# Second attention: the normed state is split into two f16 parts first and transposed by DMA; new engine orders

### What does this kernel compute?

```python
h = jnp.maximum(_layernorm(x, axis=-1), 0.0)
x = x + _L0_gnn_ref(h, adj, ...)     # attention, 8 heads
h = jnp.maximum(_layernorm(x, axis=-1), 0.0)
x = x + _L1_gnn_ref(h, adj, W, a)    # attention, 1 head
h = jnp.maximum(_layernorm(x, axis=-1), 0.0)
x = x + _L2_gnn_ref(h, adj, ...)     # GIN, two-layer MLP
h = jnp.maximum(_layernorm(x, axis=-1), 0.0)
x = x + _L3_gnn_ref(h, adj, ...)     # gated graph network, 5 GRU layers

def _L1_gnn_ref(x, adj_matrix, W, a):
    h = jnp.einsum('bni,io->bno', x, W)
    src, dst = h @ a[:128, 0], h @ a[128:, 0]
    e = src[:, :, None] + dst[:, None, :]
    e = jnp.where(e >= 0, e, 0.2 * e)
    attention = softmax(jnp.where(adj_matrix > 0, e, -9e15), axis=2)
    return jnp.einsum('bij,bjd->bid', attention, h)
```

### What was edited?

The relu and the split into high and low f16 parts are done on the normed state in SBUF as it lies (steps HS and HR, into single buffers `h1_hi_t` and `h1_lo_t`). The sync engine then issues a transposing DMA for each part into `hT_hi_t[1]` and `hT_lo_t[1]`. HS is done by VectorE for groups 0 to 2 and by ScalarE for group 3. The steps HT:1,g leave TensorE, ScalarE and VectorE. The lists of steps of TensorE, ScalarE, VectorE and GpSimd are replaced as a whole, with other PSUM banks; some steps change engines. Two pairs of semaphores are joined into one each. The diff, with the lists cut to their parts around the second attention:

```diff
 "tensor":
-        U:5@5,0 S:7@6,7 PT:4@2,4 PT:5@5,1 U:6@3,2 S:8@4,5 U:7@6,2 HT:0,3@7 HT:1,0@0 O:4@1 O:5@4 V1:0@0 D1:0@3 PT:6@2,0
...
-        O:11@1 H:0@4,2 HT:1,1@1 U:14@3,4 Y:0@2 D1:1@1 V1:1@2 PT:12@0,1 PT:13@3,2 S:15@4,5 HT:1,2@1 O:12@3 PT1:1@2
-        U:15@0,4 HT3:0@5 O1:1@2 D1:2@1 AG:0@5 O:13@6 GH:0@7 V1:2@3 GR:0@5 GU:0@1 GI:0@5 PT:14@0,2 Z:1@7 PT:15@5,6
-        PT1:2@0 O:14@2 O1:2@3 H:1@5,4 O:15@6 T:1@7 Y:1@4 AG:1@5 GH:1@7 GR:1@6 Z:2@5 HT:1,3@7 GI:1@6 GU:1@4 D1:3@7
...
+        U:5@0,4 U:6@3,7 PT:5@5,1 O:4@2 PW:4@7 S:9@5,6 U:7@1,4 HT:0,3@3 O:5@2 PT:6@1,5 U:8@2,7 KQ:3@3 S:10@5,6 O:6@2 PT:7@0,1
+        U:9@7,5 D1:0@4 V1:0@6 S:11@2,3 PT:8@7,4 O:7@5 U:10@0,1 PT1:0@2 S:12@3,4 O:8@7 S:13@1,2 O1:0@5 PT:9@4,0 U:11@6,3
...
+        V1:1@7 O:12@2 U:15@5,0 S:15@2,3 PT1:1@6 HT3:0@5 PT:13@4,1 O1:1@6 D1:2@7 AG:0@2 V1:2@1 O:13@3 GH:0@4 GI:0@7 GR:0@6
+        PT:14@5,4 PT1:2@3 GU:0@6 O1:2@1 PT:15@0,3 Z:1@5 O:14@4 O:15@6 H:1@1,6 T:1@7 GH:1@2 Y:1@4 AG:1@0 Z:2@7 GR:1@3 GU:1@0
+        GI:1@4 H:2@3,7 D1:3@1 V1:3@7 Y:2@4 HT3:1@2 PT1:3@5 AG:2@7 O1:3@4 GR:2@6 GH:2@5 T:3@1 GU:2@6 GI:2@4 GH:3@3 AG:3@7 Z:3@1
...
 "vector":
+        U:5,0 U:5,1 PT:5,0 E:6 U:6,1 PT:5,1 X1:0 SM:8 LN:1,0 O:4 U:7,0 PW:4 S:9 O:5 HT:0,3 PT:6,1 PT:6,0 E:7 SM:9 HS:0 LK:9
+        HR:0 S:10 KQ:3 U:7,1 E:8 U:9,0 PT:7,1 SM:10 PT:7,0 O:6 D1:0 E:9 S:11 E:10 O:7 PT:8,1 SM:11 PT:8,0 U:10,1 E1:0 S:12 O:8
...
+        AL:2 O:11 HS:1 AE:2 E:13 HR:1 X1:2 AL:3 LN:1,2 Y:0 LN:3,0 PL:2 D1:1 HS:2 HR:2 O:12 LA:3,0 E1:1 E:14 U:14,0 NM:14,1
...
+        HW:0 O:14 O:15 X1:3 LN:1,3 LA:1,3 AG:1 HR:3 Y:1 Z:2 LN:3,1 GM:1 GI:1 D1:3 ZD:1 N:1 E1:3 Y:2 I:1 HW:1 AG:2 O1:3 LN:2,3
...
+    "sync": """
+        HT:1,0 HT:1,1 HT:1,2 HT:1,3
     """,
...
+                for st in sync_order:
+                    g = st[2]
+                    if g >= 2:
+                        sp.wait_ge(*e_ready.at(g - 2))
+                        sp.wait_ge(*v_ready.at(g - 2))
+                    for src, dst, made, done in ((h1_hi_t, hT_hi_t[1], h1_hi, hT_hi[1]),
+                                                 (h1_lo_t, hT_lo_t[1], h1_lo, hT_lo[1])):
+                        sp.wait_ge(*made.at(g))
+                        sp.dma_start_transpose(four(dst[:, g % 2, :]), src[:, :]).then_inc(done.sem, 16)
...
                         pe.wait_ge(*src_dst_lo_ready.at(0))
+                        pe.wait_ge(*hT_hi[1].at(g))
                         pe.wait_ge(*hT_lo[1].at(g))
...
+                    elif kind == "HS":        # ScalarE, group 3
+                        g = st[1]
+                        act.wait_ge(*h_normed[1].at(g))
+                        if g >= 1:
+                            act.wait_ge(*hT_hi[1].at(g - 1))
+                        a.activation(h1_hi_t[:, :], hn[1][:, 0, :], ACT.Relu).then_inc(h1_hi.sem("scalar"), 1)
...
-                            pool.wait_ge(*(hT_ready[1] if n == 1 else h3T_ready).at(g - RHN[n]))
+                            pool.wait_ge(*(h1_lo if n == 1 else h3T_ready).at(g - RHN[n]))
...
+                    elif kind == "HS":        # VectorE, groups 0 to 2
+                        g = st[1]
+                        dve.wait_ge(*h_normed[1].at(g))
+                        if g >= 1:
+                            dve.wait_ge(*hT_hi[1].at(g - 1))
+                        v.tensor_scalar(h1_hi_t[:, :], hn[1][:, 0, :], 0.0, None, ALU.max)\
+                            .then_inc(h1_hi.sem("vector"), 1)
+                    elif kind == "HR":
+                        g = st[1]
+                        dve.wait_ge(*h1_hi.at(g))
+                        if g >= 1:
+                            dve.wait_ge(*hT_lo[1].at(g - 1))
+                        v.scalar_tensor_tensor(h1_lo_t[:, :], hn[1][:, 0, :], 0.0, h1_hi_t[:, :],
+                                               ALU.max, ALU.subtract).then_inc(h1_lo.sem, 1)
```

More of the change, by code:

```diff
@@ L111 @@
     "tensor": """
-        PH:0@0 PH:1@1 PH:2@0 PQ:0@2 HT:0,0@1 PB@0 PQ:1 PG:0@3 PG:1@4 KQ:0@2 PO@5 U:0@4,2 S:0@0,1 HT:0,1@3 PS@4 S:1@6,7 PW:0@2
-        PW:1@5 PW:2@0 U:1@1,6 U:2@7,1 S:2@6,7 S:3@2,3 KQ:1@4 ADJ:0@6 HT:0,2@7 U:3@2,3 PW:3@1 PT:0@6,4 KQ:2@7 S:4@5,6
-        O:0@0 PT:1@1,4 S:5@5,6 PT:2@0,1 O:1@4 PW:4@2 S:6@0,1 PT:3@5,4 ADJ:1@6 ADJ:2@7 O:2@5 ADJ:3@0 O:3@1 U:4@4,1
-        U:5@5,0 S:7@6,7 PT:4@2,4 PT:5@5,1 U:6@3,2 S:8@4,5 U:7@6,2 HT:0,3@7 HT:1,0@0 O:4@1 O:5@4 V1:0@0 D1:0@3 PT:6@2,0
-        S:9@4,5 S:10@6,7 KQ:3@3 U:8@1,0 O:6@2 PT:7@4,5 S:11@6,7 PT1:0@2 O:7@4 O1:0@5 U:9@2,3 PT:8@6,5 S:12@0,1
@@ L117 @@
-        U:10@2,3 U:11@4,6 O:8@5 PT:9@7,3 S:13@0,1 PT:10@5,7 O:9@2 O:10@7 S:14@2,3 U:12@5,7 Z:0@4 PT:11@0,1 U:13@6,0
-        O:11@1 H:0@4,2 HT:1,1@1 U:14@3,4 Y:0@2 D1:1@1 V1:1@2 PT:12@0,1 PT:13@3,2 S:15@4,5 HT:1,2@1 O:12@3 PT1:1@2
-        U:15@0,4 HT3:0@5 O1:1@2 D1:2@1 AG:0@5 O:13@6 GH:0@7 V1:2@3 GR:0@5 GU:0@1 GI:0@5 PT:14@0,2 Z:1@7 PT:15@5,6
-        PT1:2@0 O:14@2 O1:2@3 H:1@5,4 O:15@6 T:1@7 Y:1@4 AG:1@5 GH:1@7 GR:1@6 Z:2@5 HT:1,3@7 GI:1@6 GU:1@4 D1:3@7
-        H:2@6,5 V1:3@7 HT3:1@6 Y:2@5 PT1:3@4 AG:2@2 O1:3@4 GR:2@3 T:3@2 GH:2@4 GH:3@7 AG:3@6 GI:2@5 GU:2@3 GR:3@4
@@ L122 @@
[L122 to L126, removed]
@@ L127 @@
-        GU:14@3 GH:15@6 GR:15@4 GU:15@2 GI:15@3 GR:16@6 GI:16@7 T:17@3 GH:16@6 GH:17@2 AG:17@4 XT:0@3 GU:16@6 GU:17@7
-        T:18@6 GR:17@4 AG:18@5 GI:17@6 T:19@4 GH:18@0 GR:18@2 AG:19@1 GU:18@7 GI:18@6 AG:20@1 GH:19@0 GR:19@7 GR:20@6
-        GH:20@1 GI:19@7 GI:20@2 GU:19@6 GU:20@3 XT:1@2 PH:3@7 XT:2@3 XT:3@2 XT:4@7
+        PH:0@3 PH:1@5 PH:2@6 PB@1 PQ:0@6 HT:0,0@0 PQ:1 PG:0@7 KQ:0@0 PG:1@3 PO@5 S:0@6,7 HT:0,1@2 U:0@3,4 S:1@5,6 PS@4 S:2@2,3
+        PW:0@7 KQ:1@0 ADJ:0@6 U:1@5,1 ADJ:1@4 U:2@5,6 ADJ:2@3 S:3@4,5 ADJ:3@7 PT:0@3,1 PW:1@0 U:3@3,2 O:0@6 HT:0,2@0 PT:1@1,5
@@ new lines @@
+        PW:2@6 S:4@0,1 O:1@5 KQ:2@7 PT:2@3,0 S:5@1,2 PT:3@5,6 S:6@3,4 O:2@0 PW:3@5 S:7@1,2 U:4@6,4 O:3@5 PT:4@7,3 S:8@5,6
+        U:5@0,4 U:6@3,7 PT:5@5,1 O:4@2 PW:4@7 S:9@5,6 U:7@1,4 HT:0,3@3 O:5@2 PT:6@1,5 U:8@2,7 KQ:3@3 S:10@5,6 O:6@2 PT:7@0,1
+        U:9@7,5 D1:0@4 V1:0@6 S:11@2,3 PT:8@7,4 O:7@5 U:10@0,1 PT1:0@2 S:12@3,4 O:8@7 S:13@1,2 O1:0@5 PT:9@4,0 U:11@6,3
+        PT:10@7,4 S:14@5,6 O:9@3 U:12@7,4 PT:11@2,1 O:10@0 Z:0@6 O:11@5 H:0@0,2 U:13@3,5 PT:12@4,0 Y:0@2 U:14@1,4 D1:1@6
+        V1:1@7 O:12@2 U:15@5,0 S:15@2,3 PT1:1@6 HT3:0@5 PT:13@4,1 O1:1@6 D1:2@7 AG:0@2 V1:2@1 O:13@3 GH:0@4 GI:0@7 GR:0@6
@@ new lines @@
+        PT:14@5,4 PT1:2@3 GU:0@6 O1:2@1 PT:15@0,3 Z:1@5 O:14@4 O:15@6 H:1@1,6 T:1@7 GH:1@2 Y:1@4 AG:1@0 Z:2@7 GR:1@3 GU:1@0
+        GI:1@4 H:2@3,7 D1:3@1 V1:3@7 Y:2@4 HT3:1@2 PT1:3@5 AG:2@7 O1:3@4 GR:2@6 GH:2@5 T:3@1 GU:2@6 GI:2@4 GH:3@3 AG:3@7 Z:3@1
+        GR:3@4 H:3@2,6 HT3:2@7 GI:3@3 Y:3@5 T:4@4 GU:3@7 GH:4@2 AG:4@3 AG:5@1 GH:5@0 GR:4@5 GR:5@3 HT3:3@5 GU:4@7 GI:4@4
+        GI:5@2 AG:6@6 T:7@5 GU:5@7 GR:6@1 GI:6@2 AG:7@3 GH:6@0 GU:6@7 GH:7@5 T:8@6 GU:7@4 GI:7@3 AG:8@2 GR:7@6 GH:8@7 T:9@4
@@ new lines @@
+        GR:8@1 T:10@6 AG:9@3 GI:8@4 GU:8@2 AG:10@0 GR:9@1 GH:9@5 GI:9@6 GU:9@7 GU:10@4 T:11@3 GH:10@7 GR:10@2 AG:11@3 GI:10@5
+        T:12@6 GR:11@1 T:13@2 GH:11@4 AG:12@7 GI:11@6 GU:11@1 GH:12@5 AG:13@6 GR:12@3 GU:12@7 GI:12@3 GI:13@6 GR:13@2 T:14@7
+        GU:13@5 GH:13@4 AG:14@3 GH:14@5 T:15@2 GR:14@7 T:16@4 AG:15@2 GI:14@1 GU:14@7 AG:16@5 GR:15@4 GH:15@2 GI:15@1 GU:15@0
+        GH:16@7 GR:16@1 T:17@2 GU:16@5 GI:16@6 AG:17@4 XT:0@2 GH:17@7 T:18@5 GH:18@6 GR:17@3 AG:18@4 GI:17@5 GU:17@0 GR:18@2
@@ L130 @@
+        T:19@4 GU:18@5 GI:18@3 AG:19@0 AG:20@4 GH:19@6 GR:19@7 GR:20@4 GI:19@1 GH:20@0 GU:19@7 GI:20@2 XT:1@4 GU:20@0 XT:2@7
+        XT:3@6 XT:4@4 PH:3@7
     """,
     "scalar": """
-        PX PF PK:0 LA:0,0 PQ HT:0,0 PG:0 PG:1 PB KQ:0 PL:0 LA:0,1 PO U:0,0 U:0,1 PL:1 HT:0,1 LA:0,2 LK:0 PW:0 PW:1
-        U:1,0 U:1,1 PS PW:2 U:2,0 E:0 E:1 KQ:1 HT:0,2 E:2 PW:3 LK:3 KQ:2 E:3 U:3,0 PT:2,0 PT:2,1 E:4 LK:5 PW:4 E:5
-        X1:0 LK:6 U:4,0 LA:0,3 PT:4,0 PT:4,1 PT:5,0 PT:5,1 U:6,1 E:6 HT:1,0 HT:0,3 E:7 V1:0 E:8 PT:6,0 KQ:3 E1:0 LK:9
@@ L135 @@
[L135 to L144, removed]
+        PX PB PF LA:0,0 HT:0,0 PQ PG:0 KQ:0 PG:1 LA:0,1 PL:0 PL:1 PL:2 HT:0,1 U:0,0 PO U:0,1 LK:0 PS E:0 PW:0 LK:1 KQ:1 U:2,0
@@ new lines @@
+        E:1 PT:0,0 LA:0,2 PW:1 E:2 HT:0,2 PT:1,1 PW:2 PT:1,0 E:3 LA:0,3 KQ:2 PT:2,1 E:4 PT:3,1 LK:5 PW:3 E:5 LK:6 X1:0 PT:4,0
+        E:6 LK:7 LK:8 U:6,0 PW:4 E:7 HT:0,3 E:8 U:8,0 KQ:3 U:8,1 E:9 LK:10 U:9,1 E:10 E1:0 LK:11 PT1:0 U:10,0 V1:0 X1:1 E:11
+        PT:9,0 U:11,0 U:11,1 PT:9,1 PT:10,1 LK:12 LA:2,0 E:12 LK:13 Z:0 E:13 H:0 X1:2 U:13,1 LK:14 PT:12,0 U:13,0 U:12,0
+        PT:12,1 E:14 E1:1 U:15,0 U:14,1 V1:1 PT1:1 N:0 PT:13,1 PT:13,0 HT3:0 LK:15 I:0 AG:0 E:15 E1:2 GR:0 V1:2 PT1:2 LA:2,1
@@ new lines @@
+        PT:14,1 GN:0 GU:0 PT:15,0 Z:1 PT:15,1 HI:0 X1:3 H:1 T:1 LA:2,2 AG:1 HS:3 GH:1 Z:2 GR:1 H:2 GU:1 GN:1 V1:3 N:1 E1:3
+        HT3:1 PT1:3 AG:2 HI:1 GR:2 T:3 GH:2 LA:2,3 GN:2 AG:3 Z:3 GU:2 GH:3 GR:3 H:3 N:2 HT3:2 I:2 T:4 GN:3 AG:4 AG:5 GU:3 GH:4
+        GR:4 N:3 GR:5 GH:5 HT3:3 GU:4 I:3 GN:4 AG:6 GN:5 T:7 GU:5 GR:6 AG:7 GN:6 GU:6 T:8 AG:8 GU:7 HI:4 GR:7 T:9 GR:8 GN:7
```

(45 more changed lines are left out.)

34 lines of the change are left out of this document (15 added, 19 removed).

### Where does the old version spend its time?

The page is one execution under the profiler, slowest core; times in us unless marked ns, Lnnn a source line. Parts: engine busy times, 40 slices in busy tenths (PEclk is TensorE's granted clock), DMA queues, the critical chain, the costliest instruction groups (busy, mean ns, idle before and its releaser), DMA issues.

```text
span 246.0 us, 5690 instructions; the slowest of 8 cores (242.7 to 246.0 us)
## 1 busy us (share of the span) xinstructions
PE 233.2 (95%) x1689; PEld 160.2 (65%) x1689; DVE 215.3 (88%) x734; ACT 202.4 (82%) x546; POOL 128.8 (52%) x149
## 2 busy tenths in 40 slices
...
GB/s 152 237 263 69 3 0 0 4 1 4 0 1 3 0 5 0 0 3 1 4 0 3 0 4 0 0 3 1 0 3 1 3 0 0 3 0 1 3 43 129
DMA packets 9951, 5.82 MB, mean 24 GB/s; under 512 B 321, under 2 KB 9793, under 8 KB 9922
## 3 DMA queue, kind: packets, MB, share of 16 engines
...
## 4 chain that ended last, share of the span: by engine, by line
PE 82%; DVE 8%; ACT 4%; issue 3%; POOL 1%; DVEq 0%; ACTq 0%; POOLq 0%
PE banks L512 14%; PE banks L514 14%; PE banks L513 14%; PE banks L657 12%; PE banks L646 5%; PE banks L765 3%; PE banks L752 3%; PE banks L524 3%; DVE logit L1329 2%; PE banks L625 2%; PE banks L699 2%; PE banks L533 1%; PE banks L710 1%; PE banks L589 1%; DVE xw L1513 1%
## 5 line engine op out<-in xcount | busy, mean ns | idle before, releaser
L920 ACT ACTIVATE prob<-prob,negmax 128x128 f32<-128x128 f32 x128 | 49.5, 400 | 0.1
L1135 POOL TENSOR_TENSOR prob<-prob,rowinv 128x512 f32<-128x512 f32 x30 | 34.0, 1153 | 10.2 <-DVE rowinv L1353 10.0
L657 PE MATMUL banks<-u_t,probT 128*128 128x128 f32 x256 | 31.3, 277 | 0.0
L657 PEld LDWEIGHTS banks<-u_t,probT 128*128 128x128 f32 x256 | 30.1, 192 | 1.2 <-DVE probT L1359 0.2
L1329 DVE CUSTOM_DVE_ANT_0 logit<-banks,l_mask_t 128x128 f32<-128x128 f32 x128 | 28.0, 285 | 1.0 <-PE banks L625 1.0
L1183 POOL TENSOR_TENSOR hs_lo<-hs,hs_hi 128x512 f16<-128x512 f32 x10 | 12.5, 1252 | 29.9 <-DVE hs_hi L1507 12.0
L920 ACT ACTIVATION_READ_ACCUMULATOR prob<-prob,negmax 128x1 f32 x128 | 25.6, 200 | 0.0
L512 PE MATMUL banks<-agg_hi_t,wih_hi 128*128 128x512 f16 (+1 forms) x63 | 23.2, 369 | 0.4 <-DVE agg_lo_t L1446 0.4
L512 PE MATMUL banks<-hs_hi,whh_hi 128*128 128x512 f16 (+1 forms) x63 | 23.2, 369 | 0.1
L514 PE MATMUL banks<-hs_hi,whh_lo 128*128 128x512 f16 (+1 forms) x63 | 23.2, 369 | 0.0
L513 PE MATMUL banks<-agg_lo_t,wih_hi 128*128 128x512 f16 (+1 forms) x63 | 23.2, 369 | 0.0
...
## 6 DMA issues: line engine op xcount, KB each, us to landing
...
out<-xw ACTq DMA_DIRECT2D x2, 128.0 KB, 2.3
```

Source lines behind the costliest of these rows:

```text
L657: last = mm(bank_of(st)[:, 0:D], probT[:, b % RPT, cols(h)], u_t[:, b % RU, cols(h)], start=(h == 0), stop=(h == HEADS - 1))
L920: a.activation(prob[:, b % RP, cols(h)], prob[:, b % RP, cols(h)], ACT.Exp, scale=sign, bias=negmax[:, b % RP, h:h + 1], accum_out=rowsum[ ...
L1135: p.tensor_tensor(four(prob[:, b % RP, c]), four(prob[:, b % RP, c]), rowinv[:, b % RP, 4 * half:4 * half + 4].unsqueeze(2) .broadcast_to( ...
```

### What were the times without the change?

| | before |
|---|---|
| time, median of 3 runs (lowest to highest) | 246.67 us (246.64 to 246.93) |
| the profiled execution: its own time / span of its slowest core | 248.0 / 246.0 us |
| spans of the 8 cores | 242.7 to 246.0 us |
| TensorE busy | 233.2 us, 95% of the span |
| VectorE busy | 215.3 us, 88% |
| ScalarE busy | 202.4 us, 82% |
| GpSimd busy | 128.8 us, 52% |
| mean DMA rate | 24 GB/s |

### What did the forecast say?

The prediction took TensorE to bound the kernel where the change acts. It took the 1.79 us of removed transposes from 246.67 us and added nothing else, giving 244.9 us, with a range of 242.6 to 247.8 us.

### Faster or slower?

The edit cost 8.1% of the run time.

The changed kernel takes 267.16 us (median of 10 runs, 265.9 to 269.2) against 247.49 us for the kernel before, run beside it (median of 10; its first three runs gave the 246.67 us of the table): 1.081 times as long, interval 1.077 to 1.085. It is 19.7 us slower, and every core is: the spans of the eight run from 262.9 to 265.5 us.

What follows compares the result with a forecast made beforehand.

Steps and rivals of the forecast that it cites:

- TensorE bounds the kernel.: Where the change acts, TensorE was taken as the bound, with 82% of the chain; VectorE and ScalarE nearly full beside it.
- 1.79 us leave the engine, all of it on the chain.: Second attention: removing 16 f32 transposes from TensorE was to save 0.44 + 0.44 + 0.44 + 0.47 = 1.79 us.
- In the new orders other work stands between split and logits, so I expect that to be hidden: Second attention: DMA transposes lengthen the way from normed state to logits by about 2 us a group, expected to be hidden.
- Both have idle time elsewhere, so I put nothing of this in the sum: Three split roundings move from ScalarE to VectorE, about 1.8 us at most; idle time on both, so nothing was added.
- What they do to the rest I can't price; I add nothing and widen the range.: New orders on every engine: their effect on the rest of the kernel was put at nothing, with a wider range.
- The strongest way to the other side: DMAs of 4 us or more delay four groups' logits about 1 us each; first 45 us lose 1: 249.9 us; slower 0.27.

### Why was the prediction wrong?

**The main cause.** The lists of steps that the change puts in place of the old ones are slower than these by 19 to 21 us, however the state is transposed: 267.16 us with the DMAs, 268.28 us with the transposes put back on TensorE, 267.33 us with the transpose left out, against 247.49 us before. Of this, 11.8 us is VectorE and GpSimd holding each other up. In the kernel before, 14 of VectorE's 103 steps on two SBUF inputs began while a GpSimd step ran; with the new lists it is 35 of 95, and many of them wait, mostly until GpSimd's step ends (1.00 us for a step on 128x8 values that takes 0.15). With 75 of the 95 made to read one SBUF input each, at the same size, in the same lists, the kernel took 255.39 us, and VectorE was busy for 217.7 us in place of 229.8.

**What passes it on.** Between 60 and 110 us VectorE was busy for 48.8 of 50 us before the change and 49.6 after it. It is nearly as full as TensorE in that part of the kernel, so what VectorE loses there can hardly be made up. TensorE then finds its next tile missing: it idled 26.7 us in all where it had idled 12.8, and the granted clock fell to 0.83 for one stretch of 10 us behind a stretch in which it was busy for 6.66 of 10. That is not the whole way: about half of the loss arises behind the first attention, where 113.0 us became 123.5 although VectorE had slack. What passes it on there was not taken apart.

**"TensorE bounds the kernel."** Half right. It makes up most of the chain, but VectorE had next to no slack until about 125 us. The prediction said that VectorE runs nearly full beside TensorE and then put no cost on what the new lists do to it.

**"1.79 us leave the engine, all of it on the chain."** The transposes did leave, but a gain is not shown: with the new lists and the transposes put back on TensorE the kernel took 268.28 us, 1.1 us more than with the DMAs, and the runs of the two overlap.

**"In the new orders other work stands between split and logits, so I expect that to be hidden."** Right: with the transpose left out the kernel took 267.33 us, no less than with the DMAs, and TensorE waited only once for one of them, 1.3 us. How much the lists matter here shows in the old ones: with the DMAs put into them the kernel took 263.31 us, with 11.4 us of TensorE waiting for landings of 2.4 us each.

**"Both have idle time elsewhere, so I put nothing of this in the sum"** (the split's roundings go over to VectorE). Wrong for VectorE up to 125 us. The split moved from PSUM, where each of its subtractions took 0.66 to 0.69 us, to SBUF, where the subtraction took 0.69 to 1.52 us and the rounding 0.42 to 1.06 us. It is a small part of the loss: with the transposes back on TensorE and the split reading PSUM the loss was no smaller.

**"What they do to the rest I can't price; I add nothing and widen the range."** This is the step that failed: the term for the new lists, put at nothing, measured 19 to 21 us. A replacement of every engine's list is the largest part of the change, and it was given a mean of zero and about 3 us of range, upwards. The trace of before holds a hint: its 16 tiny VectorE steps took 156 ns in the middle and 285 at most, with GpSimd busy for half the span. Steps that stay so even either can't be held up by GpSimd or do not meet it; in the new lists the same steps met it and took up to 1000 ns.

**"The strongest way to the other side"** looked to waits for the DMAs and to one microsecond lost in the first 45 us, at 249.9 us. Neither is what came: TensorE was busy for 39.3 of the first 45 us where it had been busy for 38.0. The side was the one that came, for another reason and with six times the loss (19.7 against 3.2 us).

**What stays open.** With 75 two-input steps made one-input, the new lists are still 7.9 us slower than the old (255.39 against 247.5 us), and with GpSimd's large steps cut in both they are 10.3 us slower (257.77 against 247.45 us). Some contention was left in the first of these: the norm's apply still took up to 1.30 us and the split's subtraction 1.23 us in the mean, against 0.34 and 0.69 at best. How much of the 7.9 us that is, and how much lies in the sequence of steps, the PSUM banks or the steps that changed engine, was not taken apart.
